# Transposes of the next set's maxima placed directly behind the weighing, in the other small PSUM bank

## The chip, the cores and the metric

The kernel runs on one core of one Trainium2 chip. The metric is device time in microseconds (us). Before the change the median of 3 runs is 1739.3 us (1735.84 to 1740.15).

## What is computed

The reference is a post-norm decoder layer on x of 64 sequences x 128 tokens x 256 values (8192 tokens), all in fp32:

```
x = layernorm(x + self_attention(x))            # 16 heads of 16, causal, ALiBi bias
x = layernorm(x + cross_attention(x, ctx))      # 16 heads of 16, biases, no mask
x = layernorm(x + mixture_of_experts(x))        # 8 experts, top 2, hidden 1024
```

The change touches the two attention layers alone, which one block of the kernel computes in one long pipeline.

## The kernel before, in words

**Groups, sets, steps.** `attention_layers` works on groups of 4 sequences (512 tokens). There are 16 groups of self-attention (g = 0 to 15) and then 16 of cross-attention (`cross(g)`). A group has 4 sets: a set is 2 sequences x 8 heads. So there are 128 sets, and each engine's program has a loop `for k in range(sets)` with g = k // 4 and s = k % 4. One pass of that loop is called a step here. The order of the work is written out by hand in these loops; each engine runs its instructions in that order, and semaphores tie the engines together.

**What happens to set k.** In the order of the data:

- `maxima(k)` (TensorE, L285 and L292): approximate scores with the queries on the partitions, in bf16, into A, four banks of PSUM. `reduce_max(k)` (VectorE, L587, L589, L595, L597) takes the row maxima from three of the banks and, for the fourth, from a copy that ScalarE makes (`copy_bank`, L488), and splits them in two bf16 parts, m2. It signals `m2_ready`.
- `turn_max(k)` (TensorE, L303): two 128x128 bf16 transposes of m2 into the small bank C[0]. `take_max(k)` (VectorE, L603) copies them to mT and signals `mt_done`.
- `scores(k)` (TensorE, L319 and L325): the exact fp32 scores with the keys on the partitions, into A, with the maxima subtracted by a matmul on mT. It waits for `mt_done` of set k, and because A is reused, for `max_done` and `bank_copied` of set k + 1.
- `exps(k)` (ScalarE, L495): the exponentials of all of A in one instruction. In self-attention GpSimd then clears the future (L716).
- `weigh(k)` (TensorE, L341): weights times v into C[0]. `copy_o(k)` (ScalarE, L502) copies C[0] out and signals `o_copied`.
- `set_back(k)` (TensorE, L355): four transposes into the other small bank, C[1]. `normalise_set(k)` (VectorE, L613, L618) divides by the sums and signals `t_done`.
- `output_back(u)` (TensorE, L365), once in two sets, for u = k // 2: four transposes into C[1]. `copy_out` (ScalarE, L508) and `rest_o` (VectorE, L623) split them in two parts and signal `ot_hi` and `ot_lo`.
- `output(u)` (TensorE, L34 with at_wo): the output projection into B[0]. `residual(u)` (VectorE, L636, L643, L649) adds x and takes the statistics, GpSimd makes the deviation (L723 to L728), `normalise(u)` (ScalarE, L513) writes y.

Beside that each step makes a part of the next group's projections (L34 with at_wq, at_wk, at_wv, banks B[0] and B[1]), which ScalarE takes out of PSUM (`take_q` L464, `take_k` L472 or L474, `take_v` L481; in cross-attention VectorE takes v, L578). In cross-attention the inputs are transposed too (`turn_x`, L210), and split by `turned_x_hi` (ScalarE, L457) and `turned_x_lo` (VectorE, L571).

**TensorE's step k before.** turn_max(k); maxima(k + 1); set_back(k - 2); by s = 0, 1, 2, 3 one of output, project_k, output, project_v; scores(k); weigh(k - 1); in odd steps (s = 1 and 3, from k = 3 on) output_back((k - 3) // 2); then by s project_q, project_q, project_k, project_v (and turn_x at s = 3 ahead of a cross-attention group).

**ScalarE's step k before.** copy_bank(k + 1); by s take_k or take_v; exps(k); copy_o(k - 1); in odd steps copy_out; take_q, take_q, take_k, or take_v with the split of the next source (`source_hi`, L451); in odd steps of g >= 1 normalise, the layer norm of 256 tokens.

**VectorE's step k before.** take_max(k); reduce_max(k + 1); normalise_set(k - 2); at s = 0 and s = 2 residual; in odd steps rest_o; in cross-attention the taking of v and x.

**The waits that matter.** The head of TensorE's step reads, before:

```
297             def turn_max(k):
298                 pe.wait_ge(m2_ready, k + 1)
299                 if k >= 2:
300                     pe.wait_ge(o_copied, k - 1)
301                 b = C[0][:, :].bitcast(BF16)
```

and `weigh(k)` waits for `mt_done` of set k + 1 (L334), since both use C[0]; `set_back(k)` waits for `o_copied` of set k, `t_done` and, in even steps, `ot_lo`; `output_back(u)` waits for `t_done` alone (L360).

Of the kernel before, what the change touches and what calls it, by code (L numbers as in the profile page):

```python
# [5 lines left out]
BF16 = mybir.dt.bfloat16  # L6
# [5 lines left out]
P = 128  # L12
# [11 lines left out]
def wait(eng, sem, value):  # L24

    if not isinstance(value, int) or value > 0:
        eng.wait_ge(sem, value)
# [10 lines left out]
def attention_layers(nc, layer_groups, x_in, x_turned, ctx_turned, x1, x2_outs, w_self, w_cross, consts):  # L38
# [3 lines left out]
    sets = 4 * groups  # L42
    halves_of = 2 * groups
    XB = 4
    tag = "at_"
    with ExitStack() as c:
# [3 lines left out]
        def sem(name):  # L50
# [43 lines left out]
        C = [c.enter_context(nc.psum_tensor(f"{tag}C{i}", [P, G], FP32)) for i in range(2)]  # L94
# [12 lines left out]
        max_full, max_done, m2_ready, mt_full, mt_done = (  # L107
            sem(n) for n in ("max_full", "max_done", "m2_ready", "mt_full", "mt_done"))
        score_full, exp_done, sel_done, o_full, o_copied = (
            sem(n) for n in ("score_full", "exp_done", "sel_done", "o_full", "o_copied"))  # L110
        t_full, den_done, t_done, ot_full, ot_hi, ot_lo = (
            sem(n) for n in ("t_full", "den_done", "t_done", "ot_full", "ot_hi", "ot_lo"))
# [86 lines left out]
        def _(pe):  # L199
# [96 lines left out]

            def turn_max(k):
                pe.wait_ge(m2_ready, k + 1)
                if k >= 2:
                    pe.wait_ge(o_copied, k - 1)  # L300
                b = C[0][:, :].bitcast(BF16)
                for n in range(2):
                    last = nc.tensor.matmul(b[:, n * P:(n + 1) * P], m2[:, k % 2, n, :], ident_b[:],  # L303
                                            start=True, stop=True, is_transpose=True)
                last.then_inc(mt_full, 1)
# [23 lines left out]
            def weigh(k):  # L329

                g, np_, half = k // 4, k // 2 % 2, k % 2
                pe.wait_ge(exp_done if cross(g) else sel_done, k + 1)
                pe.wait_ge(v_done, 2 * g + np_ + 1)
                pe.wait_ge(mt_done, min(k + 2, sets))  # L334
                if k == sets - 1:
                    pe.wait_ge(o_copied, k)
                b = C[0]
                for n in range(2):
                    for quad in range(2):
                        for j in range(4):  # L340
                            last = nc.tensor.matmul(b[32 * j:32 * j + VW, (2 * n + quad) * P:(2 * n + quad + 1) * P],  # L341
                                                    v[:, g % 2, 2 * np_ + n, half * HEADS_HALF + 4 * quad + j, :],
                                                    pr[:, k % 2, 2 * quad + j // 2, n, j % 2, :], start=True, stop=True)
                last.then_inc(o_full, 1)

            def set_back(k):

                pe.wait_ge(o_copied, k + 1)
                if k >= 2 and k % 2 == 0:
                    pe.wait_ge(ot_lo, k // 2)  # L350
                if k >= 1:
                    pe.wait_ge(t_done, k)
                b = C[1]
                for m in range(4):
                    last = nc.tensor.matmul(b[:, m * P:(m + 1) * P], oq[:, k % 2, m * P:(m + 1) * P], ident[:],  # L355
                                            start=True, stop=True, is_transpose=True)
                last.then_inc(t_full, 1)

            def output_back(u):
                pe.wait_ge(t_done, 2 * u + 2)  # L360
                b = C[1]
                for half in range(HALVES):
                    for n in range(2):
                        m = 2 * half + n
                        last = nc.tensor.matmul(b[:, m * P:(m + 1) * P], on[:, u % 2, n, half * P:(half + 1) * P], ident[:],  # L365
                                                start=True, stop=True, is_transpose=True)
                last.then_inc(ot_full, 1)
# [33 lines left out]
            for k in range(sets):  # L401
                g, s = divmod(k, 4)
                more = g + 1 < groups

                turn_max(k)
                if k + 1 < sets:
                    maxima(k + 1)
                if k >= 2:
                    set_back(k - 2)
                if s == 0:  # L410
                    if more and cross(g + 1):
                        turn_x(g + 1, 1)
                    if g >= 1:
                        output(2 * g - 2)
                elif s == 1 and more:
                    project_k(g + 1, 0)
                elif s == 2 and g >= 1:
                    output(2 * g - 1)
                elif s == 3 and more:
                    project_v(g + 1, 0)  # L420

                scores(k)
                if k >= 1:
                    weigh(k - 1)
                if k % 2 == 1 and k >= 3:
                    output_back((k - 3) // 2)
                if more:
                    if s == 0:
                        project_q(g + 1, 0)
                    elif s == 1:  # L430
                        project_q(g + 1, 1)
                    elif s == 2:
                        project_k(g + 1, 1)
                    elif s == 3:
                        project_v(g + 1, 1)
                        if g + 2 < groups and cross(g + 2):
                            turn_x(g + 2, 0)
# [130 lines left out]
        def _(dve):  # L568
# [30 lines left out]
            def take_max(k):  # L599
                dve.wait_ge(mt_full, k + 1)  # L600
                if k >= 2:
                    dve.wait_ge(score_full, k - 1)
                nc.vector.tensor_copy(mT[:, k % 2].rearrange("p n q -> p (n q)"),  # L603
                                      C[0][:, :].bitcast(BF16)[:, 0:2 * P]).then_inc(mt_done, 1)

            def normalise_set(k):
                u, half = divmod(k, 2)
# [19 lines left out]
            def residual(u):  # L627
                g, np_ = divmod(u, 2)
                dve.wait_ge(out_full, u + 1)
                if cross(g):  # L630
                    dve.wait_ge(xr_ready, g - layer_groups + 1)
                else:
                    dve.wait_ge(x_loaded[g % XB], 16 * (g // XB + 1))
                if u >= 4:
                    dve.wait_ge(y_stored[u % 4], stored_before(u))
                nc.vector.tensor_tensor(y[:, u % 4].rearrange("p n d -> p (n d)"), B[0][:, :],  # L636
                                        x[:, g % XB, 2 * np_:2 * np_ + 2, :].rearrange("p n d -> p (n d)"),
                                        ALU.add).then_inc(res_done, 1)
                dve.wait_ge(res_done, u + 1)
                if u >= 2:  # L640
                    dve.wait_ge(stats_done, u - 1)
                for n in range(2):
                    ins = nc.vector.bn_stats(stats[:, u % 2, n, :], y[:, u % 4, n, :])  # L643
                ins.then_inc(bn_done, 1)
                dve.wait_ge(bn_done, u + 1)
                if u >= 2:
                    dve.wait_ge(shift_done, u - 1)
                for n in range(2):
                    ins = nc.vector.bn_aggr(mv[:, u % 2, n, :], stats[:, u % 2, n, :])  # L649
                ins.then_inc(stats_done, 1)  # L650
# [23 lines left out]
            for k in range(sets):  # L674
                g, s = divmod(k, 4)
                more = g + 1 < groups
                take_max(k)
                if k + 1 < sets:
                    reduce_max(k + 1)
                if k >= 2:  # L680
                    normalise_set(k - 2)
                if s == 0 and more and cross(g + 1):
                    turned_x_lo(g + 1, 1)
                if s == 0 and g >= 1:
                    residual(2 * g - 2)
                if s == 2 and g >= 1:
                    residual(2 * g - 1)
                if k % 2 == 1 and k >= 3:
                    rest_o((k - 3) // 2)
                if s == 3 and more and cross(g + 1):  # L690
                    take_v(g + 1, 0)
                    take_v(g + 1, 1)
                if s == 3 and g + 2 < groups and cross(g + 2):
                    turned_x_lo(g + 2, 0)
            normalise_set(sets - 2)
            residual(halves_of - 2)
            normalise_set(sets - 1)
            rest_o(halves_of - 1)
            residual(halves_of - 1)

        @block.gpsimd
        def _(pool):
# [979 lines left out]
```

## Time and profile before

| what | value |
|---|---|
| median of 3 runs | 1739.3 us |
| the profiled execution's own time | 1737.31 us |
| its span | 1735.6 us |
| mean granted clock of TensorE | 0.924 |
| TensorE matmul busy | 1463.6 us (84% of the span) |
| TensorE weight load busy | 1214.8 us (70%) |
| VectorE busy | 1054.5 us (61%) |
| ScalarE busy | 970.5 us (56%) |
| GpSimd busy | 632.2 us (36%) |
| first and last L495 (exps of sets 0 and 127) start | 34.1 us and 960.3 us |

How to read it: the shares are means over the whole kernel. The attention layers take some 930 us of it, by the first and the last of the 128 exponentials; routing, experts and the last norm follow and are the same in both kernels. TensorE's spans are partly modelled and overlap, so that a small gap between two groups of matmuls often shows only in the weight loads (PEld), marked "issue". The rows that the prediction rests on stand in a section of their own below.

### The profile page before, as it was taken

To read this page: it belongs to the slowest core of one execution; us is meant where nothing else is said; L and a number is where in the kernel's file an instruction comes from. 1 tells how busy PE (TensorE), PEld (TensorE's weight loads), DVE (VectorE), ACT (ScalarE), POOL (GpSimd) and SP (SyncE) were. 2 spreads that over 40 slices of the span, in tenths; PEclk is the share of its full clock that TensorE was granted. 3 is DMA by queue.
4 is the path that set the end of the run, shared out by engine and by line. 5 is a ranking of instruction groups with operands and counts; after the bars stand their busy time and mean duration, and the time that the engine had idled before them with its cause. 6 is when DMAs were issued, how large, how long until landed. Compare 5 with 4: busy or idle time off the path is not lost. (4 is left out here: it accounts for less than half of the span.)

```text
span 1735.6 us, 43611 instructions
## 1 busy us (share of the span) xinstructions
PE 1463.6 (84%) x17896; PEld 1214.8 (70%) x17896; DVE 1054.5 (61%) x2277; ACT 970.5 (56%) x1419; POOL 632.2 (36%) x615
## 2 busy tenths in 40 slices
PE   5999999999999999999998591223999999999950
PEld 4777777777777777777776341223999999999950
DVE  3666666666667677767766347794544454455425
ACT  3677767777766666676765220012655555555507
POOL 1544444444432222322230000055254455454326
PEclk9999999999999999999999795555999999999985
DMA  5011112112112222222111341004334433442229
GB/s 178 20 57 57 57 57 63 58 56 68 45 52 67 75 75 75 74 74 75 63 60 38 126 116 12 0 0 134 83 58 96 97 81 61 96 98 45 28 53 357
DMA packets 129795, 129.54 MB, mean 75 GB/s; under 512 B 28288, under 2 KB 116464, under 8 KB 129600
## 3 DMA queue, kind: packets, MB, share of 16 engines
q1 hardware_dynamic: 114496, 106.29, 19.6%
q0 software_dynamic: 15104, 20.48, 7.1%
q8 instruction: 143, 2.34, 0.5%
q14 instruction: 52, 0.43, 0.1%
HBM read 82.54 MB, written 44.20 MB: 73 GB/s over the span
## 5 line engine op out<-in xcount | busy, mean ns | idle before, releaser
L495 ACT ACTIVATE at_pr<-at_A 128x2048 f32<-128x2048 f32 x128 | 240.7, 1880 | 196.4 <-PE at_A L325 196.4
L587 DVE TENSOR_REDUCE at_mx<-at_A 128x12 f32<-128x1536 f32 x128 | 224.6, 1755 | 32.7 <-PE at_A L292 27.1
L34 PE MATMUL ex_D<-ex_w,ex_hT 128*128 128x256 f32 (+1 forms) x1920 | 233.8, 281 | 0.4
L34 PEld LDWEIGHTS ex_D<-ex_w,ex_hT 128*128 128x128 f32 (+1 forms) x1920 | 230.5, 184 | 3.1 <-DVE ex_raw L1426 1.9
L34 PE MATMUL ex_U<-ex_xT,ex_w 128*128 128x384 f32 (+1 forms) x1152 | 222.1, 352 | 0.0
L1482 POOL DMA_INDIRECT total<-ex_o,ex_ids x80 | 131.6, 1645 | 228.0 <-DVE ex_o L1431 196.3
L34 PEld LDWEIGHTS ex_U<-ex_xT,ex_w 128*128 128x128 f32 x1152 | 207.2, 189 | 7.4
L716 POOL TENSOR_SCALAR_AFFINE_SELECT at_pr<-at_pr 128x2048 f32<-128x2048 f32 x64 | 128.5, 2008 | 225.2 <-ACT at_pr L495 225.2
L1416 DVE TENSOR_TENSOR ex_hT<-ex_h,ex_hT 128x384 fp32r<-128x384 f32 (+1 forms) x192 | 112.6, 587 | 97.0 <-ACT ex_hT L1376 97.0
L623 DVE TENSOR_TENSOR at_oT<-at_C,at_oT 128x512 fp32r<-128x512 f32 x64 | 44.3, 692 | 178.0 <-ACT at_oT L508 178.0
L325 PE MATMUL at_A<-at_qp,at_kt 32*128 32x256 f32 x2048 | 142.5, 392 | 0.0
L341 PE MATMUL at_C<-at_pr,at_v 128*32 128x128 f32 x4096 | 139.2, 277 | 1.0 <-ACT at_oq L502 1.0
L341 PEld LDWEIGHTS at_C<-at_pr,at_v 128*32 128x32 f32 x4096 | 104.6, 110 | 43.7 <-issue 42.4
L1375 ACT ACTIVATE ex_h<-ex_U,ex_b 128x384 f32<-128x384 f32 (+1 forms) x192 | 116.7, 608 | 25.5 <-PE ex_U L34 21.4
L707 POOL TENSOR_TENSOR at_sT<-at_turned,at_sT 128x1024 fp32r<-128x1024 f32 x32 | 75.8, 2369 | 126.7 <-ACT at_sT L451 126.7
L1376 ACT ACTIVATE ex_hT<-ex_U,ex_b 128x384 fp32r<-128x384 f32 (+1 forms) x192 | 115.2, 600 | 0.0
L1466 POOL DMA_INDIRECT ex_xg<-rows,ex_ids x80 | 102.1, 1276 | 35.2 <-issue 22.6
L1348 ACT CAST ex_xT<-ex_T 128x384 fp32r<-128x384 f32 (+1 forms) x48 | 21.9, 510 | 165.4 <-PE ex_T L1299 165.4
L723 POOL TENSOR_SCALAR at_shift<-at_mv 128x2 f32<-128x2 f32 x64 | 14.8, 231 | 269.5 <-DVE at_mv L649 266.9
L34 PE MATMUL at_B<-at_wo,at_oT 128*128 128x256 f32 x768 | 108.1, 290 | 1.9 <-DVE at_oT L623 1.4
L34 PE MATMUL at_B<-at_sT,at_wk 128*128 128x512 f32 x384 | 105.8, 411 | 1.4 <-ACT at_qp L464 1.4
L34 PE MATMUL at_B<-at_wv,at_sT 128*128 128x256 f32 x768 | 106.7, 288 | 0.0
(189 smaller groups left out, 2703.3 us busy)
## 6 DMA issues: line engine op xcount, KB each, us to landing
ex_w_in<-in_w SPq DMA_DIRECT2D x16, 1024.0 KB, 6.8
at_turned<-in_x_turned SPq DMA_DIRECT2D x16, 512.0 KB, 4.0
at_x<-in_x SPq DMA_DIRECT2D x16, 512.0 KB, 3.7
x<-at_y SPq DMA_DIRECT2D x32, 256.0 KB, 2.2
at_x<-x SPq DMA_DIRECT2D x16, 512.0 KB, 3.7
at_turned<-in_ctx_turned SPq DMA_DIRECT2D x16, 512.0 KB, 4.1
rows<-at_y SPq DMA_DIRECT2D x32, 256.0 KB, 2.2
total<-at_y SPq DMA_DIRECT2D x32, 256.0 KB, 2.8
```

Of the source, the lines that this page charges most:

```text
L34: last = nc.tensor.matmul(out, pick_l(left, a), pick_r(right, b), start=(start and n == 0), stop=(stop and n == 2))
L325: last = nc.tensor.matmul(A[:, i, n, :, :], kt[rows, g % 2, half, tok], qp[rows, g % 2, half, :, tok], start=False, stop=(n == 1), skip_gr ...
L341: last = nc.tensor.matmul(b[32 * j:32 * j + VW, (2 * n + quad) * P:(2 * n + quad + 1) * P], v[:, g % 2, 2 * np_ + n, half * HEADS_HALF + 4 ...
L495: nc.scalar.activation(pr[:, k % 2].rearrange("p i n a q -> p (i n a q)"), A[:].rearrange("p i n a q -> p (i n a q)"), ACT.Exp).then_inc(e ...
L587: nc.vector.tensor_reduce(mx[:, k % 2, 0:12], A[:, 0:3].rearrange("p i n a k -> p (i n a) k"), AX, ALU.max).then_inc(max_done, 1)
L707: nc.gpsimd.tensor_tensor(sT[:, g % 2, 1], turned[:, g % 2], sT[:, g % 2, 0].bitcast(FP32), ALU.subtract).then_inc(s_lo, 1)
L716: nc.gpsimd.affine_select(out=t, in_=t, compare_op=ALU.is_ge, fill=0.0, base=0, pattern=[[0, 16], [1, P]], channel_multiplier=-1).then_inc ...
L1375: nc.scalar.activation(h[:, m % HR, 0:n], U[m % UP][:, 0:n], ACT.Silu, bias=b1[:, j, m:m + 1])
L1376: nc.scalar.activation(hT[:, par(j, ch), 0, m, 0:n], U[m % UP][:, 0:n], ACT.Silu, bias=b1[:, j, m:m + 1]).then_inc(u_done, 1)
L1416: nc.vector.tensor_tensor(hT[:, par(j, ch), 1, m, 0:n], h[:, m % HR, 0:n], hT[:, par(j, ch), 0, m, 0:n].bitcast(FP32), ALU.subtract).then_ ...
L1466: nc.gpsimd.indirect_dma_start(xg[0:n, xg_of(s), b, :], None, rows_dram, bass.IndirectOffsetOnAxis(ap=ids[0:n, e, at:at + 1], axis=0), bou ...
L1482: nc.gpsimd.indirect_dma_start(sum_dram, bass.IndirectOffsetOnAxis(ap=ids[0:n, e, at:at + 1], axis=0), o[0:n, pr, b, :], None, bounds_chec ...
```

## The change

On TensorE, `turn_max(k + 1)` is issued in step k, directly behind `weigh(k - 1)`, and no longer at the head of step k + 1 (set 0's stays at the head). It writes C[1] in place of C[0]. So it waits for `t_done` of set k - 2 in place of `o_copied`, `weigh` waits for `o_copied` in place of `mt_done`, and `set_back` and `output_back` get a wait for `mt_done`, as they write C[1] as well. On VectorE, `take_max(k + 1)` moves into step k, behind reduce_max(k + 1), normalise_set(k - 2) and the addition of the residual; `residual` is cut in two, and its statistics, now `deviation`, come behind take_max.

```diff
             def turn_max(k):
                 pe.wait_ge(m2_ready, k + 1)
-                if k >= 2:
-                    pe.wait_ge(o_copied, k - 1)
-                b = C[0][:, :].bitcast(BF16)
+                if k >= 3:
+                    pe.wait_ge(t_done, k - 2)
+                b = C[1][:, :].bitcast(BF16)
...
                 pe.wait_ge(exp_done if cross(g) else sel_done, k + 1)
                 pe.wait_ge(v_done, 2 * g + np_ + 1)
-                pe.wait_ge(mt_done, min(k + 2, sets))
-                if k == sets - 1:
-                    pe.wait_ge(o_copied, k)
+                wait(pe, o_copied, k)
                 b = C[0]
...
                 if k >= 1:
                     pe.wait_ge(t_done, k)
+                pe.wait_ge(mt_done, min(k + 3, sets))
                 b = C[1]
...
             def output_back(u):
                 pe.wait_ge(t_done, 2 * u + 2)
+                pe.wait_ge(mt_done, min(2 * u + 5, sets))
                 b = C[1]
...
-                turn_max(k)
+                if k == 0:
+                    turn_max(k)
                 if k + 1 < sets:
                     maxima(k + 1)
...
                 scores(k)
                 if k >= 1:
                     weigh(k - 1)
+                if k + 1 < sets:
+                    turn_max(k + 1)
                 if k % 2 == 1 and k >= 3:
                     output_back((k - 3) // 2)
...
                 nc.vector.tensor_copy(mT[:, k % 2].rearrange("p n q -> p (n q)"),
-                                      C[0][:, :].bitcast(BF16)[:, 0:2 * P]).then_inc(mt_done, 1)
+                                      C[1][:, :].bitcast(BF16)[:, 0:2 * P]).then_inc(mt_done, 1)
...
                                         ALU.add).then_inc(res_done, 1)
+
+            def deviation(u):
                 dve.wait_ge(res_done, u + 1)
...
-                take_max(k)
+                if k == 0:
+                    take_max(k)
                 if k + 1 < sets:
                     reduce_max(k + 1)
                 if k >= 2:
                     normalise_set(k - 2)
                 if s == 0 and more and cross(g + 1):
                     turned_x_lo(g + 1, 1)
-                if s == 0 and g >= 1:
-                    residual(2 * g - 2)
-                if s == 2 and g >= 1:
-                    residual(2 * g - 1)
+                if s % 2 == 0 and g >= 1:
+                    residual(2 * g - 2 + s // 2)
+                if k + 1 < sets:
+                    take_max(k + 1)
+                if s % 2 == 0 and g >= 1:
+                    deviation(2 * g - 2 + s // 2)
                 if k % 2 == 1 and k >= 3:
                     rest_o((k - 3) // 2)
...
             normalise_set(sets - 2)
             residual(halves_of - 2)
+            deviation(halves_of - 2)
             normalise_set(sets - 1)
             rest_o(halves_of - 1)
             residual(halves_of - 1)
+            deviation(halves_of - 1)
```

## Rows read from the trace of the kernel before

**Rows 1.** Busy time by stretch: us, PE, PEld, DVE, ACT, POOL busy (instructions), PEclk, DMA share, GB/s

```profile
400.00:440.00 40.00, 39.46 (x655) 30.10 (x643) 27.72 (x59) 28.05 (x38) 19.10 (x20) 1.00 0.19 61
...
720.00:760.00 40.00, 36.52 (x562) 29.26 (x561) 27.46 (x56) 26.72 (x37) 10.60 (x12) 1.00 0.18 57
...
920.00:960.00 40.00, 33.25 (x549) 25.76 (x547) 26.50 (x58) 21.86 (x29) 4.05 (x12) 0.91 0.12 41
```

**Rows 2.** Waits of PE, 60 to 480 us (self-attention): total us, times, longest us

```profile
PE at_A L319 <- ACT at_fourth L488: 3.7, 14, 0.3
```

**Rows 3.** Waits of PE, 500 to 920 us (cross-attention)

```profile
PE at_B L210 <- DVE at_v L578: 19.1, 14, 1.4
PE at_A L319 <- ACT at_fourth L488: 3.9, 14, 0.3
```

**Rows 4.** Timeline, self-attention, step s = 1 into s = 2: start, length, engine, work

```profile
439.98 0.66 PE L365 MATMUL at_C<-at_ident,at_on 128*128 128x128 f32 x4
...
440.39 1.63 PE L34 MATMUL at_B<-at_sT,at_wq 128*128 128x512 f32 x6
...
441.34 0.61 ACT L508 CAST at_oT<-at_C 128x512 fp32r<-128x512 f32 x1
441.86 0.12 PEld L303 LDWEIGHTS at_C<-at_ident_b,at_m 128*128 128x128 bf16 x2 [0.27 <-issue]
...
442.06 1.27 ACT L464 ACTIVATE at_qp<-at_B,at_q_scale 128x512 f32<-128x512 f32 x2
...
443.21 1.08 ACT L513 ACTIVATE at_y<-at_y,at_shift,at_rstd 128x256 f32<-128x256 f32 x2
...
444.20 0.58 ACT L488 COPY at_fourth<-at_A 128x512 f32<-128x512 f32 x1
...
444.92 0.41 PE L319 MATMUL at_A<-at_mT,at_sel 32*128 32x128 bf16 x16
```

**Rows 5.** Timeline, self-attention, step s = 0 into s = 1

```profile
434.03 0.58 ACT L502 COPY at_oq<-at_C 128x512 f32<-128x512 f32 x1
...
434.72 0.13 PEld L303 LDWEIGHTS at_C<-at_ident_b,at_m 128*128 128x128 bf16 x2 [0.37 <-issue]
...
435.85 1.76 DVE L587 TENSOR_REDUCE at_mx<-at_A 128x12 f32<-128x1536 f32 x1 [0.49 <-PE at_A L292]
...
437.70 0.24 PEld L319 LDWEIGHTS at_A<-at_mT,at_sel 32*128 32x128 bf16 x16 [0.36 <-issue]
...
437.94 1.10 PE L325 MATMUL at_A<-at_qp,at_kt 32*128 32x256 f32 x16
```

**Rows 6.** Timeline, self-attention, step s = 3 into s = 0 of two groups, ScalarE

```profile
401.69 0.57 ACT L488 COPY at_fourth<-at_A 128x512 f32<-128x512 f32 x1
...
427.72 0.59 ACT L481 COPY at_v<-at_B 128x512 f32<-128x512 f32 x1
...
430.15 0.57 ACT L488 COPY at_fourth<-at_A 128x512 f32<-128x512 f32 x1
```

**Rows 7.** Timeline, cross-attention, head of step s = 1 and head of step s = 2

```profile
645.13 0.27 PE L303 MATMUL at_C<-at_ident_b,at_m 128*128 128x128 bf16 x2
...
645.44 0.29 DVE L603 COPY at_mT<-at_C 128x256 bf16<-128x256 bf16 x1 [0.40 <-PE at_C L303]
...
651.92 0.69 DVE L623 TENSOR_TENSOR at_oT<-at_C,at_oT 128x512 fp32r<-128x512 f32 x1 [2.73 <-ACT at_oT L508]
...
652.68 0.42 PEld L355 LDWEIGHTS at_C<-at_ident,at_oq 128*128 128x128 f32 x4 [0.43 <-issue]
```

**Rows 8.** Timeline, cross-attention, step s = 3 into s = 0

```profile
667.21 0.63 PE L210 MATMUL at_B<-at_ident,at_x 128*128 128x128 f32 x4 [1.37 <-DVE at_v L578]
...
669.30 1.75 DVE L587 TENSOR_REDUCE at_mx<-at_A 128x12 f32<-128x1536 f32 x1
```

**Rows 9.** Timeline, last group of cross-attention, TensorE

```profile
942.96 0.27 PE L303 MATMUL at_C<-at_ident_b,at_m 128*128 128x128 bf16 x2 [1.55 <-ACT at_oq L502]
...
945.87 2.05 PE L325 MATMUL at_A<-at_qp,at_kt 32*128 32x256 f32 x16
```

## The prediction

> **What bounds the kernel now.** I read the busy time by stretch first. In self-attention TensorE is busy 39.46 of 40 us, in cross-attention 36.52 of 40, and VectorE and ScalarE have some 12 us of each 40 free [rows 1]. So a stall put into TensorE's queue costs its full length, unless it falls where TensorE waits anyway. The list of waits says where that is. In self-attention only L319, the first matmul of scores, waits visibly, for ScalarE's copy of the fourth bank, about 0.27 us, 14 times in 14 groups [rows 2]; in cross-attention the same, and L210 waits 1.4 us per group for the taking of v on VectorE [rows 3].
>
> The timeline shows the chain behind that copy. In an odd step (s = 1 or 3) output_back (439.98) is followed by a projection (440.39, ends 442.02). ScalarE takes it 0.04 us later (442.06), then runs normalise (443.21) and then copy_bank (444.20, ends 444.78), and L319 starts at 444.92 [rows 4]. The reader is to see that each of these starts as the one before ends: from output_back to the next scores there is no slack on ScalarE, since copy_out, the work before, ends at 441.95, 0.11 us before L464. At s = 3 it is the same with take_v (L481, 427.72) and the copy of the fourth bank at 430.15 [rows 6].
>
> In an even step the end of the chain is on VectorE: L587 waits for maxima, runs 1.76 us, ends at 437.61, and the weight load of scores follows at 437.70 [rows 5]. And there turn_max is late by a little: its weight load starts at 434.72, 0.11 us after copy_o has ended (434.03 + 0.58), with a gap of 0.37 us [rows 5], where in the odd step, in which copy_o is long done, the gap behind the same kind of projection is 0.27 [rows 4]. So about 0.1 us of each even step is the wait for C[0].
>
> **The change, part by part.**
>
> *A: turn_max no longer waits for copy_o (even steps).* Its new condition in C[1], t_done of set k - 2, stands only two short VectorE instructions behind m2_ready, and weigh follows the scores by over 1 us (L325 alone takes 1.10 [rows 5]), so I cost it at nothing; it would show as a wait ahead of the transposes. TensorE does the two transposes ahead of the projection and not behind it; their own time stays in the queue. maxima, L587 and scores come earlier by the wait alone: 0.10 (0.37 - 0.27) to 0.12 us, I take 0.12. 62 even steps outside the last group: 62 x 0.12 = -7.4 us. The bounds are 0 (the scores held by another path) and 0.2 (the transposes' whole time).
>
> *B: output_back waits for mt_done of the set just turned (odd steps).* The transposes it waits for stand directly ahead of it. From L303's start to L603's start it takes 0.31 us (645.13 to 645.44), the copy 0.29 [rows 7], and from the end of a VectorE instruction to a weight load that waited for it 0.07 (651.92 + 0.69 = 652.61 to 652.68) [rows 7]. That makes 0.67, with the matmul's start a little behind its weight load 0.68 to 0.70. Before, output_back started where turn_max now starts. So output_back, and queued behind it the projection, maxima, set_back and scores, come 0.68 later. TensorE alone gets back what turn_max took at the head of the next step, some 0.2 (both rows of L303 have a length of 0.27 to 0.29 with pipelining in it), so its own path loses 0.48. ScalarE gets nothing back: the projection's end is 0.68 later, and take, normalise, copy_bank and scores with it. I take 0.68 where rows 4 and 6 show that chain as the bound: self-attention's odd steps from k = 5 to 61, 29 of them, and s = 1 of 15 cross-attention groups: 44 x 0.68 = +29.9. k = 3 has no normalise yet and takes TensorE's 0.48. Sum: +30.4. The bounds for each step are 0.48 - 0.28 = 0.2 in cross-attention and 0.48 in self-attention (were ScalarE's chain not the bound) and 0.78 (VectorE or a release 0.1 late).
>
> The Trainium skill ("TensorE: Matmul & The Clock Gate", "Part 2: What happens when you issue a matmul") states that TensorE pulls a weight load ahead of matmuls in flight; by it the first weights of output_back would be in place when the wait ends, and B would be some 0.03 us x 44 = 1.3 us smaller. The row speaks for the other: L355's weight load begins only after its release [rows 7], and the sum above keeps it.
>
> *C: cross-attention's s = 3.* Here the stall is covered. TensorE waits 1.37 us for the taking of v (L210 at 667.21) [rows 8], and that follows exps, copy_o, copy_out and rest_o. output_back will end 0.68 later, just as copy_out could start anyway behind copy_o: as in rows 4, where output_back ends 0.70 ahead of copy_out (440.64 against 441.34), 0.0 to 0.05 us late. If exps were shorter, that cover would be gone. In return VectorE's copy of the maxima (0.29 us) no longer stands directly ahead of L587 (669.30) [rows 7, 8], which the scores at s = 0 wait for. Net -0.12 per group, 16 times with k = 63: -1.9 us; bounds +0.05 and -0.2 each.
>
> *D: the last group.* There is no projection to fill in, and turn_max waits 1.55 us for copy_o (942.96) [rows 9], twice. That goes; what is late next is exps, whose end maxima waits for, so I count 0.7 + 0.6, and with less of a queue at the odd steps -1.5 us in all; bounds 0 and -3.
>
> *At nothing:* the statistics come some 0.3 us later on VectorE in even steps. Their result is wanted by normalise in the next odd step, some 9 us on (443.21 for a residual of the step before [rows 4]), and VectorE has 12 us in 40 free [rows 1]; if that cover were gone, normalise would be late by the same 0.3. set_back's new wait is for a copy made in the step before. No DMA moves, and neither SP's nor GpSimd's queue changes order.
>
> *Sum:* +30.4 - 7.4 - 1.9 - 1.5 = +19.6 us on the profiled execution's own time of 1737.3 (span 1735.6). The median of the runs is 2 us higher, so 1739.3 + 19.6 = 1758.9; I forecast 1759. By stages: self-attention's groups (430.15 - 401.69 = 28.46 us from one copy of the fourth bank at s = 0 to the next [rows 6]) grow by 2 x 0.68 - 2 x 0.12 = 1.12 us, cross-attention's by 0.68 - 3 x 0.12 = 0.32.
>
> **The rivals.**
>
> *R1, TensorE's path decides and ScalarE's doesn't.* Then a self-attention odd step costs 0.48, and in cross-attention nearly nothing at s = 1 since L319 waits 0.28 there now [rows 3]: 31 x 0.48 + 15 x 0.2 - 7.4 - 1.9 - 1.5 = +7 us, 1746. For it: ScalarE is busy only 28 of 40 us [rows 1]. Against: rows 2 and 4, start upon end. Chance 0.10.
>
> *R2, the other side: faster.* The mechanism is that the stall at output_back is hidden behind exps in all odd steps, as at cross-attention's s = 3: copy_out (441.34) can't start earlier than now [rows 4], and if what follows hung on copy_out and not on the projection, the stall would cost nothing. Then A, C and D stay: -10.8 us, 1728. It decides if an odd step costs less than 10.8 / 45 = 0.24 us. Against: L464 starts 0.04 after the projection's end and 0.11 after copy_out's, so 0.11 is all that could be hidden. Chance 0.05.
>
> *R3, nothing is gained and B stands in every odd step.* 62 x 0.68 = +42 us, 1781: the 0.37 gap [rows 5] would be the projection's own, and C's cover too thin. Chance 0.06.
>
> *R4, the clock.* The new gaps make the chip grant TensorE half its clock (1.2 of 2.4 GHz) for a while in each group. The price is in the tail: after gaps of 1.5 us and more the 16 matmuls of L325 took 2.05 us there [rows 9], and the granted clock of that stretch is 0.91 [rows 1]. At full clock they take 1.10 [rows 5]; that is 0.95 more, and with as much again for the rest of the step (an estimate) some 2 us; one such step in each group is 30 x 2 = +60 on top, 1820. Against: cross-attention has a gap of 1.37 us in each group [rows 3, 8] at a granted clock of 1.00 [rows 1]; the new ones are under 0.5. Chance 0.02. The Trainium skill describes this, short idle times between groups of matmuls that bring the clock down again and again while PSUM banks are cycled ("TensorE: Matmul & The Clock Gate", "A second HAM failure mode: psum-queue depth-cycling"); the trace so far doesn't agree.
>
> *R5, some of A and B cancels so that nothing can be measured,* beyond R1: an odd step costs 0.25 to 0.45 us. Chance 0.04.
>
> **How the numbers follow.** My forecast has 0.73. A measurement of this kernel can tell 0.3%, 5.2 us, from no change: 1734.1 to 1744.5. Faster is R2, 0.05; within is R5 and the low edge of R1, 0.08; slower is the rest, 0.87. The forecast's own bounds are: A at 0.05 to 0.15 (-3 to -9), B at 0.6 to 0.78 (+27 to +35), C and D at their ends (0 to -6): +12 to +32. The range reaches to R1 below and takes in the upper bound: 1746 to 1773; left out are R2, R3, R4, R5 and what is off by more, under 0.2.
>
> **What would show it.** In the changed trace PE should wait at output_back for VectorE's copy of the maxima, some 0.45 to 0.5 us, about 60 times; the copy should start 0.31 after L303 in odd steps. In self-attention a group should take 29.6 us for 28.5, in cross-attention 0.3 more than now. L464 or L481 should still follow the projection at once in odd steps, and L319 the copy of the fourth bank, with more idle time before it than 0.27. In even steps the gap before L303's old place should be gone and scores follow L587. L210's wait for L578 should stay at s = 3, a little shorter. The prediction is wrong if groups of self-attention take 28.46 us or less (R2), or if output_back's wait is there and its steps grow by 0.48 or less (R1), or if the clock of any stretch before 920 us is under 1.00 (R4).

## The result, and the profile after

The changed kernel takes 1756.3 us (median of 4 runs, 1754.01 to 1759.24), against 1738.5 us for the one before in the same comparison: 17.8 us more. The ratio is 1.0105, with a 95% interval of 1.0083 to 1.0126. The profiled execution took 1755.03 us, with a span of 1753.3 us; so the two profiles differ by 17.7 us as well. The forecast was 1759, slower.

Line numbers move a little: in the changed kernel weigh is L339, set_back L354, take_q L467, take_v L484, copy_bank L491, exps L498, copy_o L505, copy_out L511, normalise L516, reduce_max L590 to L600, take_max L606, normalise_set L616 and L621, rest_o L626. L303, L319, L325 and L365 are as before.

The busy times from the page of the changed kernel: VectorE's and GpSimd's are as before within 0.5 us, TensorE's is 4.3 us lower, ScalarE's 3.0 us higher with the same number of instructions. So no engine has noticeably more to do; the span is longer.

```profile
span 1753.3 us, 43737 instructions
## 1 busy us (share of the span) xinstructions
PE 1459.3 (83%) x17896; PEld 1209.3 (69%) x17896; DVE 1054.5 (60%) x2277; ACT 973.5 (56%) x1419; POOL 632.7 (36%) x615
```

What TensorE waits for in self-attention, 60 to 480 us (total us, times, longest), the answer to [rows 2]:

```profile
PE at_C L365 <- DVE at_mT L606: 13.3, 28, 0.5
PE at_A L319 <- ACT at_fourth L491: 5.1, 13, 0.4
PE at_C L303 <- DVE at_on L621: 0.7, 1, 0.7
```

and in cross-attention, 510 to 930 us, the answer to [rows 3]:

```profile
PE at_C L365 <- DVE at_mT L606: 13.3, 28, 0.5
PE at_A L319 <- ACT at_fourth L491: 10.2, 14, 0.7
PE at_B L210 <- DVE at_v L581: 9.3, 14, 0.7
```

The reader is to see three things. There is a new wait, 28 times 0.47 us in each half: output_back (L365) waits for VectorE's copy of the maxima. The old wait of the scores for the copy of the fourth bank has not gone but grown, from 0.3 to 0.4 in self-attention and from 0.3 to 0.7 in cross-attention: so TensorE had its work done earlier than ScalarE's chain, and the end of the step is set by that chain. And L210's wait for v has halved, from 1.4 to 0.7 us: there the new stall fills time that was lost anyway.

The timeline shows an odd step, s = 3 into s = 0 of self-attention (start, length, engine, line, work):

```profile
440.40 0.28 PE L303 MATMUL at_C<-at_ident_b,at_m 128*128 128x128 bf16 x2
440.73 0.29 DVE L606 COPY at_mT<-at_C 128x256 bf16<-128x256 bf16 x1 [1.09 <-PE at_C L303]
441.13 0.42 PEld L365 LDWEIGHTS at_C<-at_ident,at_on 128*128 128x128 f32 x4 [0.62 <-issue]
441.16 0.63 PE L365 MATMUL at_C<-at_ident,at_on 128*128 128x128 f32 x4 [0.48 <-DVE at_mT L606]
...
441.55 1.67 PE L34 MATMUL at_B<-at_wv,at_sT 128*128 128x256 f32 x12
...
443.26 0.59 ACT L484 COPY at_v<-at_B 128x512 f32<-128x512 f32 x1 [0.84 <-PE at_B L34]
...
443.74 1.05 ACT L454 CAST at_sT<-at_turned 128x1024 fp32r<-128x1024 f32 x1
...
444.69 1.10 ACT L516 ACTIVATE at_y<-at_y,at_shift,at_rstd 128x256 f32<-128x256 f32 x2
...
445.69 0.57 ACT L491 COPY at_fourth<-at_A 128x512 f32<-128x512 f32 x1
...
446.40 0.41 PE L319 MATMUL at_A<-at_mT,at_sel 32*128 32x128 bf16 x16 [0.40 <-ACT at_fourth L491]
```

The transposes start at 440.40; the copy starts 0.33 us later, takes 0.29, and the weight load of output_back follows 0.11 after its end, the matmul 0.03 after that: 0.76 us from L303 to L365. Then the projection ends at 443.22, ScalarE takes it at 443.26 after 0.84 us of idle time (it had finished copy_out), and from there to the scores each instruction starts as the one before ends. The Trainium skill ("TensorE: Matmul & The Clock Gate", "Part 2: What happens when you issue a matmul") states that weight loads are pulled ahead of matmuls in flight; across this wait the trace shows none of it, as the load at 441.13 comes after the copy's end at 441.02.

An even step, s = 2 into s = 3, the answer to [rows 5]:

```profile
433.70 0.11 PEld L303 LDWEIGHTS at_C<-at_ident_b,at_m 128*128 128x128 bf16 x2 [0.20 <-issue]
433.70 0.29 PE L303 MATMUL at_C<-at_ident_b,at_m 128*128 128x128 bf16 x2
433.77 1.22 PEld L34 LDWEIGHTS at_B<-at_sT,at_wk 128*128 128x128 f32 x6
433.80 1.62 PE L34 MATMUL at_B<-at_sT,at_wk 128*128 128x512 f32 x6
434.03 0.29 DVE L606 COPY at_mT<-at_C 128x256 bf16<-128x256 bf16 x1 [0.37 <-PE at_C L303]
...
435.35 0.10 PEld L285 LDWEIGHTS at_A<-at_blocks,at_past 32*128 32x128 bf16 x4 [0.35 <-issue]
```

No one waits for the copy, the transposes follow weigh at once, and the projection follows 0.10 us behind them. This is where the even steps gain: copy_o is no longer waited for.

The first matmul of scores (L319) starts once in each step, so the differences of its starts between the two traces say where the time went. Summed over the steps (s = 1 to 2 of self-attention, for one, went from 7.21 to 7.95 us; each term is rounded by itself):

| term of the prediction | steps | forecast, us | measured, us |
|---|---|---|---|
| A, even steps | 62 | -7.4 | -10.0 |
| B, odd steps with ScalarE's chain as the bound | 44 | +29.9 | +31.6 |
| B, k = 3 | 1 | +0.5 | +0.6 |
| C, odd steps with the stall covered | 16 | -1.9 | -2.2 |
| D, last group | 3 | -1.5 | -1.2 |
| start, k = 1 | | 0 | 0.0 |
| after the last scores | | 0 | -1.2 |
| sum | | +19.6 | +17.7 |

### The profile page after: what moved, and what is told of

It is laid out like the page before. It is cut to its first block and busy times, and to the rows that moved or that the text cites. A ratio compares the mean times of both kernels' runs of the same rounds, so it can differ in the third digit from the quotient of the medians.

```text
span 1753.3 us, 43737 instructions
## 1 busy us (share of the span) xinstructions
PE 1459.3 (83%) x17896; PEld 1209.3 (69%) x17896; DVE 1054.5 (60%) x2277; ACT 973.5 (56%) x1419; POOL 632.7 (36%) x615
## 5 line engine op out<-in xcount | busy, mean ns | idle before, releaser
L498 ACT ACTIVATE at_pr<-at_A 128x2048 f32<-128x2048 f32 x128 | 240.6, 1880 | 187.3 <-PE at_A L325 187.3
L590 DVE TENSOR_REDUCE at_mx<-at_A 128x12 f32<-128x1536 f32 x128 | 224.8, 1756 | 95.5 <-PE at_A L292 95.5
L325 PE MATMUL at_A<-at_qp,at_kt 32*128 32x256 f32 x2048 | 142.0, 391 | 0.0
L339 PE MATMUL at_C<-at_pr,at_v 128*32 128x128 f32 x4096 | 139.2, 277 | 1.0 <-ACT at_oq L505 1.0
L339 PEld LDWEIGHTS at_C<-at_pr,at_v 128*32 128x32 f32 x4096 | 104.6, 110 | 43.7 <-issue 42.4
L1436 DVE TENSOR_TENSOR ex_raw<-ex_D,ex_b 128x256 f32<-128x256 f32 x80 | 33.8, 423 | 118.2 <-PE ex_D L34 118.0
```

The source lines that it names most:

```text
L325: last = nc.tensor.matmul(A[:, i, n, :, :], kt[rows, g % 2, half, tok], qp[rows, g % 2, half, :, tok], start=False, stop=(n == 1), skip_gr ...
L498: nc.scalar.activation(pr[:, k % 2].rearrange("p i n a q -> p (i n a q)"), A[:].rearrange("p i n a q -> p (i n a q)"), ACT.Exp).then_inc(e ...
L590: nc.vector.tensor_reduce(mx[:, k % 2, 0:12], A[:, 0:3].rearrange("p i n a k -> p (i n a) k"), AX, ALU.max).then_inc(max_done, 1)
```

## The experiments

Each kernel was timed in 4 to 11 runs. The kernel before had a median of 1737.1 us in the comparison of e1 to e4 and 1737.2 in that of e5 to e8; distances from the changed kernel go by way of it, with +17.8 us for the changed kernel. Where a kernel's steps are given, they are again the differences between starts of the first matmul of scores in its trace.

**e1: the even steps alone.** The early place and C[1] only for the sets that are turned in even steps; the others stay at the head of the next step in C[0]:

```diff
+        def early(k):
+            return k % 2 == 1
...
-                b = C[1][:, :].bitcast(BF16)
+                b = C[early(k)][:, :].bitcast(BF16)
...
-                if k == 0:
+                if not early(k):
                     turn_max(k)
...
-                if k + 1 < sets:
+                if k + 1 < sets and early(k + 1):
                     turn_max(k + 1)
```

The waits follow the bank: `t_done` and `mt_done` at C[1]'s users where the set is early, `o_copied` and weigh's `mt_done` where not; VectorE's take_max goes with it.

> Early transposes in C[1] for the sets turned in even steps only; those of odd steps stay at the head of the next step in C[0]. Theory (the cost is output_back's wait for the copy, the gain is the wait for copy_o): no wait of L365 on L606's kind of copy, even steps 0.17 us shorter than before (as in the changed kernel, 62 of them), odd steps as before: 10 to 12 us faster than before, 1726 to 1729. Rival (early placement costs time by itself, whatever the bank): even steps would be no shorter than before, 1738 or more.

Measured: 1723.95 us (1723.68 to 1727.86), ratio 0.9939 (0.9924 to 0.9954). That is 13.1 us faster than before, 2 us below the low end of what the theory gave. Its even steps sum to -9.3 us, the odd ones to -0.3, the last group to -2.7, which the expectation had left out. TensorE's waits in self-attention hold no L365 (here L374), and the scores (here L324) wait for the copy of the fourth bank as in [rows 2]:

```profile
PE at_A L324 <- ACT at_fourth L500: 3.7, 14, 0.3
PE at_C L308 <- DVE at_on L630: 1.4, 1, 1.4
```

(The second line is one step, k = 6; the last section comes back to it.) So the early place is worth its gain, and half the change makes a kernel that is faster than the one before.

**e2: the odd steps alone.** The same with

```diff
-            return k % 2 == 1
+            return k > 0 and k % 2 == 0
```

> The other half of the change: early transposes in C[1] for the sets turned in odd steps only. Theory: self-attention's odd steps +0.7 us, cross-attention's s = 1 +0.7, its s = 3 -0.1; even steps as before or 0.05 longer or shorter: 26 to 31 us slower than before, 1765 to 1770, and e1's and e2's differences add up to the whole change's 17.8 within 3 us. Rival (the halves interact, a late odd step eats the next even step's gain): the sum of both is off by more than 5 us.

Measured: 1768.03 us (1766.2 to 1769.27), ratio 1.0186 (1.0171 to 1.0200). The 44 steps of B sum to +32.0 us (0.73 each), the even ones to -0.6, C to -2.6. From the kernel before, e1 is at -13.1 and e2 at +30.9, together +17.8: the whole change's 17.8. So the halves don't interact, as far as the medians can tell.

**e3: the same place, another bank.** The changed kernel, with the odd steps' transposes in B[0], which is free then (its last user's `k_done`, `v_done` or `res_done` is waited for, and `output`, its next, waits for `mt_done`):

```diff
+        def big(k):
+            return k > 0 and k % 2 == 0 and (k % 4 == 2 or not cross(k // 4 + 1))
...
-                b = C[1][:, :].bitcast(BF16)
+                b = (B[0] if big(k) else C[1])[:, :].bitcast(BF16)
...
             def output_back(u):
                 pe.wait_ge(t_done, 2 * u + 2)
-                pe.wait_ge(mt_done, min(2 * u + 5, sets))
+                if not big(2 * u + 4):
+                    pe.wait_ge(mt_done, min(2 * u + 5, sets))
```

> The changed kernel with the odd steps' transposes at the same early place, but in B[0], which output_back doesn't write (C[1] stays where the next group or the one after it is cross-attention, s = 3). So the place stays and the bank's wait goes. Theory (the bank's wait is the cost): no wait at L365 in those steps; the projection is later by the transposes' 0.1 us alone, odd steps +0.1 where they were +0.7: 44 x 0.6 = 26 us faster than the changed kernel, 1728 to 1733. Rival (the place is the cost: the transposes and the change of matmul shape in front of output_back and the projection): odd steps stay at +0.5 or more, 1750 or more.

Measured: 1726.42 us (1725.64 to 1729.15), ratio 0.9945 (0.9932 to 0.9959), some 28 us below the changed kernel and a little below the 1728 to 1733 expected. The 44 steps of B sum to +3.2 us, 0.07 each where they were 0.72. The timeline of an odd step (L313 is the transposes, L377 output_back):

```profile
425.15 0.28 PE L313 MATMUL at_B<-at_ident_b,at_m 128*128 128x128 bf16 x2
425.27 0.61 PE L377 MATMUL at_C<-at_ident,at_on 128*128 128x128 f32 x4
425.63 1.67 PE L34 MATMUL at_B<-at_wv,at_sT 128*128 128x256 f32 x12
```

From L313 to L377 it takes 0.12 us in place of 0.76. So it isn't the place in the order that costs: it is the bank that the transposes and output_back share. While both are in C[1] the kernel needs the wait, since output_back's four transposes write all of the bank, the columns that VectorE is still to copy among them. The Trainium skill ("PSUM — Partial Sum Buffer", "PSUM bank collisions raise a hardware error") states that two engines must not touch the same partitions of one bank at the same time, even at other addresses in it, and that guarding by bank is the simple form of the rule; by it other columns of C[1] would not help either. No run here shows that.

**e4: a shorter chain on ScalarE.** The changed kernel, with the norm of the output moved from the end of the odd step to behind copy_bank of the next one:

```diff
                 if k + 1 < sets:
                     copy_bank(k + 1)
+                if s % 2 == 0 and k >= 6:
+                    normalise(k // 2 - 3)
...
-                if s == 1 and g >= 1:
-                    normalise(2 * g - 2)
-                elif s == 3 and g >= 1:
-                    normalise(2 * g - 1)
+            normalise(halves_of - 3)
             copy_o(sets - 1)
```

> The changed kernel with ScalarE's normalise moved from the end of the odd step to behind copy_bank in the next step, so that ScalarE's chain from the projection to scores is 1.1 us shorter. The wait at output_back stays. Theory (ScalarE's chain carries the delay on to scores): odd steps become bound by TensorE's own path: self-attention s = 1 to 2 +0.45 over before, s = 3 to 0 +0.15, cross-attention s = 1 to 2 +0.2 to +0.25; L319 no longer waits for the copy of the fourth bank; 12 to 18 us faster than the changed kernel, 1738 to 1744. Rival (TensorE's path alone carries it): no change against the changed kernel, 1755 to 1757.

Measured: 1736.25 us (1735.3 to 1739.4), ratio 1.0004 (0.9995 to 1.0013), some 19 us below the changed kernel, where 12 to 18 were expected. Its waits in self-attention:

```profile
PE at_C L365 <- DVE at_mT L605: 13.3, 28, 0.5
PE at_C L303 <- DVE at_on L620: 1.5, 5, 0.9
```

The stall at output_back is whole (28 times 0.47), but the scores wait no more for the copy of the fourth bank. Over before, self-attention's s = 1 to 2 is at +0.54, s = 3 to 0 at +0.27, cross-attention's s = 1 to 2 at -0.10, for which +0.45, +0.15 and +0.2 were expected. The last is a clear miss; e5 has its reason. The second line above shows a cost of the move: at s = 0 of self-attention the transposes now wait for t_done, and the 62 even steps gain 7.6 us in place of 10.0 (see the last section).

**e5: the same move in the kernel before.** Without it e4 can't be read, as the move gains by itself. The edit is that of e4, in the kernel before.

> The kernel before with ScalarE's normalise moved behind copy_bank of the next step, and nothing else. Theory (in the odd steps ScalarE's chain sets the scores, with 0.04, 0.31 and 0.28 us more than TensorE's own path): self-attention s = 1 to 2 -0.04, s = 3 to 0 -0.31, cross-attention s = 1 to 2 -0.28; 14 x 0.35 + 15 x 0.28 = 9 us faster than before, 1728. Rival (the wait of L319 is only apparent, TensorE's path is as long): within 3 us of before, 1734 or more.

Measured: 1726.33 us (1724.64 to 1727.27), ratio 0.9940 (0.9926 to 0.9953). The steps: -0.07, -0.34 and -0.36 where -0.04, -0.31 and -0.28 were expected. So ScalarE's chain was the bound of the odd steps already before the change, in self-attention's s = 1 to 2 by no more than 0.07 us. And now the change can be priced with the chain out of the way: in the 44 steps of B, e4 less e5 is 10.6 + 10.9 = 21.5 us, where it was 31.6 with the chain. The other 10 us are what ScalarE's chain does not give back.

The 21.5 us are 0.49 a step, which looks like the 0.48 that the prediction gave for TensorE's own loss, but it is the mean of two different sizes. By kind, e4 less e5 is 0.61 in self-attention's odd steps (0.54 + 0.07 and 0.27 + 0.34) and 0.26 in cross-attention's s = 1 (-0.10 + 0.36); with the chain they are 0.73 and 0.70. In self-attention the projection behind output_back starts 0.73 us later and maxima 0.59 later (in step 57, counted from the first matmul of its scores, 2.68 and 4.37 us in e5, 3.41 and 4.96 in e4), so TensorE gets back 0.14 at the head of the next step and not 0.2. In cross-attention TensorE had idle time there already: set_back (L355) waited for `ot_lo`, the signal of rest_o (L622 here). The waits of e5, 500 to 920 us, and its timeline in one such step:

```profile
PE at_C L355 <- issue: 3.9, 14, 0.3
...
644.70 0.69 DVE L622 TENSOR_TENSOR at_oT<-at_C,at_oT 128x512 fp32r<-128x512 f32 x1 [2.74 <-ACT at_oT L508]
...
645.46 0.42 PEld L355 LDWEIGHTS at_C<-at_ident,at_oq 128*128 128x128 f32 x4 [0.44 <-issue]
```

The weight load of set_back starts 0.07 us after rest_o ends. In e4 this wait is gone from the list, so some 0.3 us of the stall fills time that TensorE lost anyway. The kernel before has the same wait, 14 times 0.28 us.

**e6: the early place at cross-attention's s = 3 too.** e1 with

```diff
-            return k % 2 == 1
+            return k % 2 == 1 or (k % 4 == 0 and cross(k // 4))
```

> e1 with the early place also for the set turned at s = 3 of cross-attention, where the changed kernel's trace shows the stall at output_back covered by the wait for v. Theory: cross-attention's s = 3 to 0 shorter by the 0.14 to 0.16 us of the changed kernel and of e2, 15 times: 2.2 us faster than e1, 1721 to 1723. Rival (in those steps the stall costs something once the rest is faster): as e1 or slower.

Measured: 1723.22 us (1723.04 to 1724.73), ratio 0.9925 (0.9911 to 0.9938). Against e1 the medians are 0.7 us apart, which the runs can't tell from nothing; in the traces the 16 steps of C are at -2.6 us where e1's are at +0.1. So in these steps the stall costs nothing, and VectorE's copy out of the way of reduce_max gains 0.16.

**e7: all that gains.** e6 with the edit of e4.

> e6 with normalise moved behind copy_bank: the early place where it gains, and the shorter chain on ScalarE. Theory: the gains add, 1737 - 13 - 2 - 9 = 1713 us (1710 to 1716). Rival (they share a wait): 1718 or more.

Measured: 1712.07 us (1709.68 to 1714.45), ratio 0.9857 (0.9839 to 0.9875): 25 us faster than the kernel before and some 43 faster than the changed one. The gains add: -9.6 in the even steps, -10.9 in those of B, -2.6 in those of C. Its waits in self-attention, where L324 is the scores and L374 output_back:

```profile
PE at_B L213 <- DVE at_v L589: 0.7, 1, 0.7
PE at_B L34 <- issue: 0.5, 1, 0.5
PE at_C L374 <- DVE at_mT L614: 0.5, 1, 0.5
```

The wait of the scores for the copy is gone from the list, and nothing in it recurs.

**e8: VectorE's part undone.** The changed kernel with take_max behind the statistics:

```diff
-                if k + 1 < sets:
-                    take_max(k + 1)
                 if s % 2 == 0 and g >= 1:
                     deviation(2 * g - 2 + s // 2)
+                if k + 1 < sets:
+                    take_max(k + 1)
```

> The changed kernel with VectorE's copy of the maxima behind the statistics in the even steps, which undoes the splitting of residual. The copy comes up to 1 us later in even steps, and nothing on TensorE wants it before set_back of the next step. Theory (nothing hangs on it in even steps): within 2 us of the changed kernel, 1754 to 1759. Rival (the split is what keeps the even steps short): even steps 0.2 us longer or more, 1768 or more.

Measured: 1755.84 us (1754.27 to 1757.42), ratio 1.0107 (1.0090 to 1.0124), the same as the changed kernel; its even steps are at -0.18 and -0.14 as there. The splitting of residual neither gained nor cost.

## Why the prediction was right, point by point

*What bounds the kernel.* The reading that scores at the end of an odd step hang on ScalarE's chain and in an even step on VectorE and TensorE held: e5 gained 10.9 us in the odd steps and nothing in the even ones. In self-attention's s = 1 to 2 it is a near tie, though: there e5 gained only 0.07 us a step.

*A, the even steps.* The mechanism held, the size was short: 0.12 forecast, 0.16 measured (10.0 us in 62 steps; e1 alone 9.3). The wait for copy_o is 0.10 of it, as the row said. The rest is in the matmuls' order. Before, in the step of [rows 5], it took 1.82 us from the start of the projection (433.13) to that of maxima (434.95); now from L303 (433.70) to maxima (435.35) it takes 1.65. The transposes stand ahead of matmuls of their own shape, 128 rows, and take 0.10 there, where it was 0.20 to 0.23 ahead of maxima's 32-row ones; half of that is lost again, as maxima's first weight load now has a gap of 0.35 us behind the projection (435.35), where the transposes' had 0.27 without the wait [rows 4]. The prediction had held that their own time stays. That part is read off two timelines, and no kernel was made for it.

*B, the odd steps.* Forecast 0.68 a step, measured 0.72 (31.6 us in 44), with e2 at 0.73. The round trip was built from rows of other instructions, and each was near: to the copy 0.33 for 0.31, the copy 0.29, to the weight load 0.11 for 0.07, to the matmul 0.03. That is 0.76 from matmul to matmul, of which 0.73 reach the projection behind. The claim that ScalarE gives nothing back is shown by e4 against e5, and the bank as the cause by e3. TensorE's own loss of 0.48 was mis-sized: it is 0.61 in self-attention and 0.26 in cross-attention's s = 1. In the forecast it carried only k = 3, +0.5, which measured +0.6.

*C, covered at cross-attention's s = 3.* Held, -2.2 for -1.9. The prediction said that L210's wait for v would get a little shorter; it halved.

*D, the last group.* -1.2 for -1.5: maxima wait there for exps now, once for 0.86 us, as the prediction had it.

*At nothing.* e8 shows it for VectorE's order. One thing was missed: turn_max's new condition, t_done, was costed at nothing, and once in self-attention it did hold the transposes, 0.7 us (last section).

*The rivals.* R1, TensorE's path alone, is what e4 looks like (its sizes, 0.48 and 0.2 over before, came out as 0.54 and 0.27 in self-attention and -0.10 in cross-attention); the unmoved kernel, with 0.73 and 0.70, is not. R2's hiding was found in C only. R3 and R5 fall with e1 and e2. R4, the clock, didn't come. By stretch (us, PE, PEld, DVE, ACT, POOL busy, granted clock, DMA share, GB/s):

```profile
400.00:440.00 40.00, 38.41 (x639) 29.78 (x641) 27.29 (x58) 26.58 (x37) 16.53 (x18) 1.00 0.19 61
720.00:760.00 40.00, 37.09 (x587) 28.45 (x580) 28.05 (x62) 28.35 (x36) 9.04 (x15) 1.00 0.24 72
```

Self-attention's TensorE is a us in 40 less busy, with two gaps of 0.47 us in each group of 29.6, and the full 2.4 GHz are granted, 1.00 in both stretches and in every other from 40 to 920 us. By this the trace doesn't agree that short idle times between groups of matmuls bring the clock down ("TensorE: Matmul & The Clock Gate", "A second HAM failure mode: psum-queue depth-cycling" in the Trainium skill), not at this size and number.

The forecast total was 1.9 us too high: A gained 2.6 us more than forecast, B and k = 3 cost 1.8 more, C and D were off by 0.3 each with opposite signs, and 1.2 lie behind the last scores, where nothing was forecast. That last piece differs from before by -2.6 to +0.3 us in the traces of e1 to e8, and by +0.3 in e8, whose kernel is nearly the changed one; so it is taken for scatter between executions. That the total came so close is in part luck, since the errors of A and B have opposite signs.

## What to carry to other kernels

Before a small step is put into the gap behind another, look at who uses its buffer next in the same queue: two transposes in a shared PSUM bank cost nothing in the steps where the next user is far, and a whole round trip over VectorE (0.76 us here) where it stands right behind. Follow what is delayed beyond the stalled engine: ScalarE's in-order chain made 0.61 us into 0.73 in self-attention, and in cross-attention, where TensorE had idle time to take up the stall, 0.26 into 0.70. And when one edit has steps of both signs, make them apart: here half of it was worth keeping, and a move on the chain that was found to be the bound gained as much again.

## What was not expected of the hardware

VectorE splits the maxima in two small instructions, 16 elements per partition, which take 0.18 us each in most steps of the changed kernel (438.63 and 438.84 us, for two). In one step of self-attention (k = 6) they took 0.45 and 1.21 us. GpSimd was subtracting the cross-attention weights then, in instructions of 1.28 us:

```profile
76.37 0.45 DVE L598 CAST at_m<-at_mx 128x16 bf16<-128x16 f32 x1
76.76 1.28 POOL L747 TENSOR_TENSOR at_wk<-at_w_cross_in,at_wk 128x512 fp32r<-128x512 f32 x1
76.86 1.21 DVE L600 TENSOR_TENSOR at_m<-at_mx,at_m 128x16 bf16<-128x16 f32 x1
...
78.84 0.27 PE L303 MATMUL at_C<-at_ident_b,at_m 128*128 128x128 bf16 x2 [0.74 <-DVE at_on L621]
```

L600 ends at 78.07, 0.03 us after L747 does, and the early transposes were held 0.74 us by it. In the kernel before the two splits took 1.16 and 1.21 us in the same step, but there the transposes stood later and didn't wait; in e1, with 1.14 and 1.20, they waited 1.4 us. The Trainium skill ("SBUF — State Buffer", "Who interferes with whom") states that VectorE and GpSimd share a pair of ports under an exclusive lock; the trace agrees with a wait of about one GpSimd instruction.

The experiments moved the overlap about, and the lengths went with it. In e7, at k = 6, the first split began 0.02 us ahead of GpSimd's instruction and took 0.18 us:

```profile
76.22 0.18 DVE L606 CAST at_m<-at_mx 128x16 bf16<-128x16 f32 x1
76.24 1.29 POOL L755 TENSOR_TENSOR at_wq<-at_w_cross_in,at_wq 128x512 fp32r<-128x512 f32 x1
```

And in e4, at s = 0 of self-attention, the first split falls into GpSimd's subtraction for the next source (L716) and ends 0.03 us after it, in 13 steps from k = 8 to 56:

```profile
236.22 2.37 POOL L716 TENSOR_TENSOR at_sT<-at_turned,at_sT 128x1024 fp32r<-128x1024 f32 x1 [1.37 <-ACT at_sT L454]
...
237.77 0.85 DVE L597 CAST at_m<-at_mx 128x16 bf16<-128x16 f32 x1
```

It took 0.85 us there, against 0.27 in the same steps of the changed kernel. So the shorter chain on ScalarE brought VectorE's split forward against GpSimd's instruction, and a part of what it gave went into the longer split. That GpSimd is the cause is read from where the splits end; no kernel was made for it.
